# A two-layer graph network on 50,000 nodes, from 128-row tiles in rolled loops to a feature-major, unrolled form

## What was changed

The state is kept with features on the partitions: two halves of the nodes (and two halves of the slots) side by side, 64 partitions each, so that a tile of 128 x 512 floats holds 1,024 rows. Every weight becomes a 128 x 128 block-diagonal stationary operand with the same 64 x 64 block twice, and data is the moving operand, 512 columns at a time. The slots make 25 blocks (24.5 wide), the nodes 49 (48.75 wide). The node state of the second layer stays in SBUF (`hn`, 24,960 columns); rows are turned back by matmuls with the identity and stored for the gathers. Messages are five matmuls added up in one PSUM bank, of which four take the gathered state, unmasked and masked by type, and one the bias by a one-hot matrix; the sum over a segment is a multiply-add scan of VectorE along the columns. The gates of a slot block are six matmuls and an identity matmul, those of a node block three. Layernorm is done by matmuls with a centring and a mean matrix, and with Ln and Exp on ScalarE. The order is fixed on the host and unrolled: 99 jobs (source, node, destination blocks) make the first part; then three steps' node blocks (147) run ahead while GpSimd builds the table; then each step runs 25 slot blocks, with the remaining 98 node blocks put beside and between them. The scatter of the result is issued inside the last step, eight indirect DMAs behind every eight gathers.

The core of the diff (the first part, with its 99 jobs, is told below it):

```diff
+        jobs = []
+        for i in range(SBLK):
+            jobs += [("src", i), ("node", 2 * i), ("dst", i)]
+            if 2 * i + 1 < NSUB:
+                jobs.append(("node", 2 * i + 1))
...
+        AHEAD = 3
+        REST = 6
+        its = [(None, n) for n in range(AHEAD * NSUB)]
+        todo = AHEAD * NSUB
+        for k in range(STEPS):
+            for i in range(SBLK):
+                n = todo if i % 4 != 3 and todo < STEPS * NSUB else None
+                todo += n is not None
+                its.append((k * SBLK + i, n))
+            for _ in range(REST if k < STEPS - 1 else 0):
+                n = todo if todo < STEPS * NSUB else None
+                todo += n is not None
+                its.append((None, n))
+        assert todo == STEPS * NSUB
...
+            def step_gather(g):
+                k, i = g // SBLK, g % SBLK
+                if i == 0 and k:
+                    st_rs.wait_all(pool, k * SBLK)
+                    st_rn.wait_all(pool, k * NSUB)
+                q_x.wait(pool, g - 4)
+                for q in range(tiles_in[i]):
+                    g_st.mark(gather(gring[g % 4][:, q * D:(q + 1) * D], state[k][:, :], src_row, 8 * i + q), g)
...
+                if LAST + i + 4 < STEPS * SBLK:
+                    step_gather(LAST + i + 4)
+                b_row.wait(pool, row_turn["s", LAST + i])
+                for q in range(tiles_in[i]):
+                    f_sc.mark(pool.indirect_dma_start(out=out[:, :],
+                                                      out_offset=bass.IndirectOffsetOnAxis(ap=own_q[:, 8 * i + q:8 * i + q + 1], axis=0),
+                                                      in_=rows_s[(LAST + i) % 3][:, q * D:(q + 1) * D], in_offset=None,
+                                                      bounds_check=N - 1, oob_is_err=False), i)
+            f_sc.wait_all(pool, SBLK)
...
+                    w = width(g % SBLK, SCOL)
+                    b_x.wait(dve, g)
+                    ld_code.wait(dve, g)
+                    q_m.wait(dve, g - 1)
+                    for e in range(3):
+                        w_mask.mark(V.scalar_tensor_tensor(xe[e][:, 0:w], code_b[g % 3][:, 0:w], float(e + 1), xe0[g % 2][:, 0:w],
+                                                           ALU.is_equal, ALU.mult))
+                g = s_at(t - 1)
...
+                    i, w = g % SBLK, width(g % SBLK, SCOL)
+                    ld_code.wait(dve, g)
+                    q_m.wait(dve, g)
+                    q_ga.wait(dve, g - 2)
+                    w_scan.wait(dve, g - 1)
+                    ins = V.tensor_tensor_scan(acc[g % 2][:, 0:w], flag_b[g % 3][:, 0:w], ps[:, MB, 0:w],
+                                               acc[(g - 1) % 2][:, W - 1:W] if i else 0.0, ALU.mult, ALU.add)
+                    if i == 0:
+                        link(ins)
+                        ins = V.memset(acc[g % 2][D:P, 0:PADS], 0.0)
+                    if i == SBLK - 1:
...
-                def messages(i):
-                    a_ev.wait(pe, at(i))
-                    a_msg.wait(pe, at(i) - 1)
-                    for j in range(Q):
-                        last = nc.tensor.matmul(psf[:, 512 + j * 256:768 + j * 256], hT[:, j * P:(j + 1) * P], wl[:, :],
-                                                start=True, stop=True)
-                    one(a_mm, at(i), last)
...
-                def tile_sums(i):
-                    a_res.wait(pe, at(i))
-                    a_sum.wait(pe, at(i) - 1)
-                    one(a_agg, at(i), sums(i, D, 3))
...
-                def gates_nodes(u):
-                    def body(i):
-                        b_ev.wait(pe, at(i), u + 1)
-                        if u == 0:
-                            b_pre.wait(pe, at(i) - 1, 3)
-                            b_gate.begin(pe, at(i))
-                        else:
-                            b_pre.wait(pe, at(i), 1)
-                        for j in range(Q):
-                            last = nc.tensor.matmul(gates_b()[:, j, 0:3 * D], hT_b[:, (u * Q + j) * P:(u * Q + j + 1) * P],
-                                                    wh[:, :], start=True, stop=True)
-                        b_gate.mark(last)
-                    return body
-                pipeline(pe, NQ, [(3, gates_slots), (2, transpose_slots), (1, gates_nodes(0)), (0, transpose_nodes(0)),
-                                  (2, tile_sums), (1, messages), (0, transpose_src), (1, gates_nodes(1)), (0, transpose_nodes(1))], back=3)
...
+            v_h.wait(pe, NR - 1)
+            a_t.wait(pe, NR - 1)
+            fixes = 1
+            for t in turns:
+                g = s_at(t + 1)
+                if g is not None:
+                    g_st.wait(pe, g)
+                    b_x.wait(pe, g - 1)
+                    for u in pairs(width(g % SBLK, SCOL)):
+                        ins = mm(part(ps[:, XB, :], u), part(gring[g % 4], u), ident[:, :], start=True, stop=True)
+                    q_x.mark(ins)
+                g = s_at(t - 2)
+                if g is not None:
+                    w_hs.wait(pe, g)
+                    b_row.wait(pe, row_turn["s", g] - 1)
+                    if g >= LAST:
+                        ld_x1s.wait(pe, g - LAST)
+                    for u in pairs(width(g % SBLK, SCOL)):
+                        ins = mm(part(ps[:, TB, :], u), part(h_s[g % 4], u), ident[:, :], start=True, stop=g < LAST)
+                        if g >= LAST:
+                            ins = mm(part(ps[:, TB, :], u), part(x1_s[(g - LAST) % 3], u), ident[:, :], start=False, stop=True)
+                    q_t.mark(ins)
+                m = n_at(t - 2)
+                if m is not None:
+                    b, c, end = m % NSUB, m % NSUB * W, m >= (STEPS - 1) * NSUB
+                    w_hn.wait(pe, m)
+                    b_row.wait(pe, row_turn["n", m] - 1)
+                    if end:
+                        ld_x1n.wait(pe, b)
+                    for u in pairs(width(b, NCOL)):
+                        ins = mm(part(ps[:, TB, :], u), hn[:, c + u * P:c + (u + 1) * P], ident[:, :], start=True, stop=not end)
+                        if end:
+                            ins = mm(part(ps[:, TB, :], u), part(x1_n[b % 3], u), ident[:, :], start=False, stop=True)
+                    q_t.mark(ins)
+                g = s_at(t)
+                if g is not None:
+                    w = width(g % SBLK, SCOL)
+                    w_scan.wait(pe, g - 1)
+                    if g == LAST:
+                        pe.wait_ge(s_tailv, 1)
+                        mm(ps[0:PADS, MB, 0:1], flip[0:TAIL, P - PADS:P], tail_ids[:, 0:1], start=True, stop=True).then_inc(s_tailp, 1)
+                        pe.wait_ge(s_tailv, 2)
+                    ld_oh.wait(pe, g)
+                    b_x.wait(pe, g)
+                    mm(ps[:, MB, 0:w], blp[:, :], oh_b[g % 3][:, 0:w], start=True, stop=False)
+                    mm(ps[:, MB, 0:w], wt[:, M0, :], xe0[g % 2][:, 0:w], start=False, stop=False)
+                    for e in range(3):
+                        w_mask.wait(pe, g, e + 1)
+                        ins = mm(ps[:, MB, 0:w], wt[:, M1 + e, :], xe[e][:, 0:w], start=False, stop=e == 2)
+                    q_m.mark(ins)
+                g = s_at(t - 1)
+                if g is not None:
+                    w = width(g % SBLK, SCOL)
+                    w_ts.wait(pe, g)
+                    q_in.mark(mm(ps[:, INB, 0:w], ident[:, :], r_s[g % 2][:, 0:w], start=False, stop=True))
+                m = n_at(t + 1)
+                if m is not None:
+                    w, c = width(m % NSUB, NCOL), m % NSUB * W
+                    turn = gate_turn["n", m]
+                    w_hn.wait(pe, m - NSUB)
+                    b_r.wait(pe, turn - 1)
+                    q_r.mark(mm(ps[:, RB, 0:w], wt[:, HR, :], hn[:, c:c + w], start=True, stop=True))
+                    b_z.wait(pe, turn - 1)
+                    q_z.mark(mm(ps[:, ZB, 0:w], wt[:, HZ, :], hn[:, c:c + w], start=True, stop=True))
+                    w_tn.wait(pe, m - 1)
+                    q_hn.mark(mm(ps[:, HNB, 0:w], wt[:, HN, :], hn[:, c:c + w], start=True, stop=True))
+                g = s_at(t)
+                if g is not None:
+                    w, h = width(g % SBLK, SCOL), h_s[g % 4]
+                    turn = gate_turn["s", g]
+                    ld_h.wait(pe, g)
+                    b_r.wait(pe, turn - 1)
+                    mm(ps[:, RB, 0:w], wt[:, HR, :], h[:, 0:w], start=True, stop=False)
+                    b_z.wait(pe, turn - 1)
+                    mm(ps[:, ZB, 0:w], wt[:, HZ, :], h[:, 0:w], start=True, stop=False)
+                    w_ts.wait(pe, g - 1)
+                    q_hs.mark(mm(ps[:, HSB, 0:w], wt[:, HN, :], h[:, 0:w], start=True, stop=True))
+                    if g % SBLK == SBLK - 1:
+                        fixes += 1
+                        pe.wait_ge(s_fixin, fixes)
```

(146 more changed lines are left out.)

1706 lines of the change are left out of this document (680 added, 1026 removed).

## The program it belongs to

```python
def _layernorm(x, axis=-1, eps=1e-05):
    m = jnp.mean(x, axis=axis, keepdims=True)
    v = jnp.var(x, axis=axis, keepdims=True)
    return (x - m) / jnp.sqrt(v + eps)

# x (50000, 64); src, dst (25000,), sorted by dst; edge_attr (25000, 64); edge_type (25000,) of 0..3; all float32
def _L0_gnn_ref(nfeats, efeats, src, dst, W_msg_w, W_msg_b, W_apply_w, W_apply_b):
    m = jnp.concatenate([nfeats[src], efeats], axis=1) @ W_msg_w.T + W_msg_b
    agg = segment_sum(m, dst, N_NODES)
    deg = segment_sum(ones, dst, N_NODES)
    h_neigh = agg / jnp.maximum(deg, 1.0)[:, None]
    return relu(jnp.concatenate([nfeats, h_neigh], axis=1) @ W_apply_w.T + W_apply_b)

def _L1_gnn_ref(feat, W, b, w_ih, w_hh, b_ih, b_hh, src, dst, etypes):
    h = feat
    for _ in range(5):
        h_all = jnp.einsum('nd,ted->nte', h, W) + b       # 4 edge types
        a = segment_sum(h_all[src, etypes], dst, N_NODES)
        gi, gh = a @ w_ih.T + b_ih, h @ w_hh.T + b_hh
        r, z = sigmoid(i_r + h_r), sigmoid(i_z + h_z)     # thirds of gi and gh
        n = tanh(i_n + r * h_n)
        h = (1.0 - z) * n + z * h
    return h

h = maximum(_layernorm(x), 0.0)
x = x + _L0_gnn_ref(h, edge_attr, src, dst, ...)
h = maximum(_layernorm(x), 0.0)
return x + _L1_gnn_ref(h, ..., src, dst, edge_type)
```

## Where the time went without the edit

| | |
|---|---|
| median of 3 runs | 3904.77 us (3903.06 to 3909.43) |
| span of the profiled execution | 3902.9 us |
| TensorE busy | 3032.6 us, 78%, 19006 records |
| VectorE busy | 2753.5 us, 71% |
| ScalarE busy | 2050.6 us, 53% |
| GpSimd busy | 2028.1 us, 52%, 2073 instructions |
| DMA | 307.59 MB, mean 79 GB/s |
| mean granted TensorE clock | 0.945 of 2.4 GHz |

### Its profile

The page is one execution under the profiler, slowest core; times in us unless marked ns, Lnnn a source line. Parts: engine busy times, 40 slices in busy tenths (PEclk is TensorE's granted clock), DMA queues, the critical chain, the costliest instruction groups (busy, mean ns, idle before and its releaser), DMA issues. The chain is left out here.

```text
span 3902.9 us, 85065 instructions
## 1 busy us (share of the span) xinstructions
PE 3032.6 (78%) x19006; PEld 2582.3 (66%) x19006; DVE 2753.5 (71%) x7574; ACT 2050.6 (53%) x4558; POOL 2028.1 (52%) x2073
## 2 busy tenths in 40 slices
PE   2457728888868899799997999989999899999000
PEld 2356627777757788688886888868888687777000
DVE  3568966666657788688886888868888788888100
ACT  1234413333356677577775777757777567776000
POOL 5667787777567752254432644316444073330676
PEclk9999999999999999899998999989999899999555
DMA  6554432222222232132221322213222232332110
GB/s 104 97 111 140 136 107 60 61 63 62 54 66 68 70 87 78 59 86 81 82 80 60 84 83 81 79 60 84 83 81 81 69 99 90 93 92 66 45 43 27
DMA packets 238579, 307.59 MB, mean 79 GB/s; under 512 B 58266, under 2 KB 146763, under 8 KB 238522
## 3 DMA queue, kind: packets, MB, share of 16 engines
q1 hardware_dynamic: 175770, 257.14, 22.0%
q0 software_dynamic: 62752, 49.80, 6.5%
HBM read 161.13 MB, written 147.51 MB: 79 GB/s over the span
## 5 line engine op out<-in xcount | busy, mean ns | idle before, releaser
L576 POOL DMA_INDIRECT rings<-state,idx_st x980 | 986.1, 1006 | 892.1 <-ACT stage L625 612.1
L1376 PE MATMUL ps<-wh,shared 128*128 128x192 f32 x3920 | 728.5, 329 | 0.0
L1376 PEld LDWEIGHTS ps<-wh,shared 128*128 128x128 f32 x3920 | 635.5, 193 | 0.6
L1363 PE MATMUL ps<-wg,stack 128*128 128x256 f32 x1960 | 565.5, 391 | 12.9 <-DVE stack L1154 12.8
L1241 PE MATMUL ps<-ident,stage 128*64 128x128 f32 x2546 | 444.8, 308 | 110.8 <-ACT stage L625 63.4
L1348 PE MATMUL ps<-wl,hT 128*128 128x256 f32 x1960 | 488.9, 392 | 0.0
L1241 PEld LDWEIGHTS ps<-ident,stage 128*64 128x64 f32 x2546 | 312.9, 128 | 196.2 <-issue 123.3
L1348 PEld LDWEIGHTS ps<-wl,hT 128*128 128x128 f32 x1960 | 353.0, 190 | 60.1
L754 ACT ACTIVATE shared<-ps 128x512 f32<-128x512 f32 x490 | 290.8, 593 | 184.7 <-PE ps L1376 184.7
L1363 PEld LDWEIGHTS ps<-wg,stack 128*128 128x128 f32 x1960 | 300.9, 194 | 115.2 <-DVE stack L1154 13.9
L1279 PE MATMUL ps<-same,parts 128*64 (+3 forms) x3528 | 281.7, 236 | 101.9 <-DVE parts L1110 85.7
(11 more groups left out here) (132 smaller groups left out, 5773.4 us busy)
## 6 DMA issues: line engine op xcount, KB each, us to landing
nring<-state SPq DMA_DIRECT2D x240, 256.0 KB
state<-hnew SPq DMA_DIRECT2D x192, 256.0 KB
state<-h_slot SPq DMA_DIRECT2D x245, 128.0 KB, 2.1
rings<-state,idx_st POOLq DMA_INDIRECT x980
state<-hnew SPq DMA_DIRECT2D x69, 192.0 KB
h_slot<-in_dst_row SPq DMA_DIRECT2D x14, 896.0 KB, 4.3
nring<-in_x SPq DMA_DIRECT2D x65, 192.0 KB
h_tab<-stage SPq DMA_DIRECT2D x65, 192.0 KB
```

The lines of the kernel that those rows point to most:

```text
L576: pool.indirect_dma_start(out=ring[:, t * D:(t + 1) * D], out_offset=None, in_=state[k][:, :], in_offset=bass.IndirectOffsetOnAxis(ap=idx_ ...
L1363: nc.tensor.matmul(o, stack[:, j * P:(j + 1) * P], wg[:, :], start=True, stop=False)
L1376: last = nc.tensor.matmul(gates_b()[:, j, 0:3 * D], hT_b[:, (u * Q + j) * P:(u * Q + j + 1) * P], wh[:, :], start=True, stop=True)
```

## Expected

TensorE was taken to bound the steps, GpSimd the last one. Start 70, first part 730, node blocks ahead 565, four steps 1620 and last step 510 make 3495 us; with the clock about 3550, range 3380 to 3780.

## Measured

Faster: a run takes 8.4% less time than it did.

The changed kernel takes 3577.49 us as the median of 4 runs (3576.28 to 3579.29), beside 3903.91 us for the kernel before (3900.55 to 3909.43): a ratio of 0.9159, 95% interval 0.9146 to 0.9172.

The account below looks back on a forecast made before the run.

Parts of the forecast that it names:

- A step's work on TensorE: A step with all node blocks: 24.5 slot blocks at 11.5 us, 48.75 node blocks at 3.5 us, 452 us of TensorE against 460.
- The float32 matmul of 512 columns: TensorE's large matmuls in slot and node blocks: 0.87 us each, from a measured 1.79 ns a column.
- Node blocks under the making of the table: Ahead of the steps: three steps' 147 node blocks run beside the table's making, 3.85 us each with waits, 565 us.
- The first part: Before the node blocks that run ahead: 70 us to start, then 99 jobs at 7.3 us, 730 us.
- Four steps: The steps before the last: 24.5 slot and about 24.5 node blocks, 405 us each with the turning bank's switches, 1620 us.
- The last step: Last step with the scatter beside it: GpSimd's 392 gathers and scatters at 1.3 us, 510 us, above TensorE's 320.
- The clock: Dense stretches: granted clock a little under full, taking the sum from 3495 to about 3550 us.
- The other side: First part and node blocks ahead: TensorE at the early stages' pace, 4100 us in all; slower than before had 0.08.

## Afterwards

### Why the prediction was right, and where its terms were off

The main cause of the gain is the order of the work. The changed kernel leaves TensorE idle for 400 us where the kernel before left it idle for 870, while TensorE's busy time rose, from 3033 to 3178 us. So the gain of 326 us isn't less work for the engine that sets the time. It hangs on two overlaps: the node blocks of three steps run while GpSimd builds the table, and the scatter of the result runs beside the last step. The changed kernel takes 3577 us. With the node blocks put back into the steps it takes 4078, with the scatter put back behind the last step 3665, and with both put back 4219. The kernel before takes 3904 (3914 on the chip of those runs). In this kernel the two overlaps are worth some 640 us together, and without them the rest of the rewrite is some 305 us slower than the kernel before. Put back alone, the node blocks cost 501 us and the scatter 88; some 50 us come only with both.

Those 305 us aren't shown to be the price of the new layout. Most of them stand ahead of the steps: with both overlaps undone the first messages come at 1361 us, in the kernel before at 1096; from there the five steps take 2591 us against 2554, and the scatter behind them 266 against 253. And ahead of the steps the order differs too. GpSimd makes the table in two passes of indirect DMAs (times in ns, then first and last start in us). The kernel before starts them at 29 us, beside its first stage, has 112 of the second pass done ahead of the steps, and makes the rest beside its first step:

```profile
L494 POOL DMA_INDIRECT node_row<-val_st,idx_st x196: 973/978/1360, 28.8 to 327.5; - x196
L506 POOL DMA_INDIRECT val_st<-node_row,idx_st x196: 947/953/7437, 331.3 to 1320.0; - x196
```

The changed kernel starts them when all gathers of its first part are issued:

```profile
L502 POOL DMA_INDIRECT node_row<-row_ids,own_q x196: 982/985/7077, 821.3 to 1094.8; - x196
L482 POOL DMA_INDIRECT src_row<-node_row,src_q x196: 941/1117/1438, 1098.7 to 1370.2; - x196
```

With only 12 node blocks ahead this left TensorE busy for 51 of 452 us (window, its us, busy time of PE, PEld, DVE, ACT and POOL, granted clock, DMA share, GB/s):

```profile
905.00:1357.00 452.00, 51.49 (x171) 29.22 (x172) 40.15 (x51) 32.48 (x51) 338.57 (x344) 0.55 0.08 11
```

So the node blocks fill, for the most part, a hole that the rewrite itself had opened, by the place that it gave the table in GpSimd's queue. An estimate: GpSimd has 784 indirect DMAs ahead of the steps, some 1020 us at 1.3 us each, so with the table made beside the first part some 300 us of the 1357 could go. No run has that order, so whether the new layout by itself is slower or faster than the old one stays open.

Point by point:

- **A step's work on TensorE changes little.** The forecast summed 452 us of TensorE for a step with all node blocks, beside 460 that it read for the kernel before. Measured in the new form with all of them in the step: 474 to 477 us, in a step of 515 to 518; before, 462 in one of 496. So the prediction's claim that TensorE stays the bound of a step, with about as much to do, was right: VectorE lost 36% of its busy time and ScalarE 32%, the instructions fell from 85,065 to 37,331, and a step got no shorter by it, as TensorE and not they set its length. The size was off by 5%. The float32 matmul of 512 columns was taken at 0.87 us, though the rate quoted for it, 1.79 ns a column, gives 0.92; the value taken was the better one. It took 0.86 us from start to start, as these lines of the timeline of the run with both overlaps undone show (start us, us; two records for each matmul):

```profile
2013.39 1.02 PE L1093 MATMUL ps<-work,wt 128*128 128x512 f32 x2
2014.25 1.02 PE L1095 MATMUL ps<-work,wt 128*128 128x512 f32 x2
2015.11 1.02 PE L1101 MATMUL ps<-work,wt 128*128 128x512 f32 x2
```

- **Node blocks under the making of the table.** Forecast 565 us for 147 blocks at 3.85 us each, measured 521, 3.5 us each: TensorE was busy 517 of them. The waits that were added to each block weren't there. In the changed kernel the time in which GpSimd makes the table would otherwise be lost to TensorE, as the window above shows. As a gain over the kernel before it counts for less, since that kernel made most of its table beside other work.
- **The first part.** Forecast 800 us with the start (99 jobs at 7.3 us are 723 and not the 730 that were written), measured 905. This is the term that failed by most. I counted TensorE's matmuls for the 99 jobs and gave VectorE no place in the sum. In the 25 turns of a source block VectorE runs a reciprocal of 512 columns in 3.3 us, in front of the copy and the normalisation that TensorE's next matmul needs:

```profile
402.18 3.33 DVE L750 RECIPROCAL nwork<-work 128x512 f32<-128x512 f32 x1
...
407.57 1.10 PE L929 MATMUL ps<-work,wt 128*128 128x512 f32 x2 [3.19 <-DVE work L774]
```

  With the reciprocal and the product behind it moved to the end of the turn, and nothing else, that part ended at 793 us and the kernel took 3462 us. VectorE is busy only 42% of this part, so its share didn't show the wait; the order inside one turn did. Of the 112 us, 78 are waits for VectorE and 31 a slower pace of TensorE that went with them. The Trainium skill, "VectorE: DVE Perf Modes", section "First, the fixed hardware budget", says that a reciprocal is an iterative divide with a repeat count of 8. The trace agrees in direction: 3.26 us as the mean of the 25, against 0.68 for a product of the same 512 columns, 4.8 times as long.
- **Four steps.** Forecast 1620 us, measured 1657. Waits for the one PSUM bank through which rows are turned back were foreseen and are there (14.6 us in a step of 406). What the sum left out is that the node blocks of the final pass, which fall into the third and fourth step, also turn the first layer's result and add it, four more 128-column matmuls a block. The first two steps take 405 and 406 us; the second, third and fourth are, by window:

```profile
1831.00:2237.00 406.00, 382.16 (x1318) 205.81 (x1317) 206.27 (x302) 142.87 (x225) 196.03 (x196) 0.99 0.32 91
2237.00:2662.00 425.00, 405.87 (x1520) 229.18 (x1519) 206.78 (x302) 142.88 (x225) 198.21 (x198) 0.99 0.34 101
2662.00:3083.00 421.00, 394.33 (x1486) 222.88 (x1485) 199.25 (x293) 137.32 (x217) 194.28 (x195) 0.99 0.34 101
```

  The third and fourth are 35 us longer together than two of the first kind, nearly the whole miss of 37.
- **The last step.** Forecast 510 us by GpSimd's 392 indirect DMAs at 1.3 us each, measured 495. GpSimd is what bounds it: with the scatter put behind the step the same matmuls took 317 us.
- **The clock.** 55 us were set aside for a clock under full in the dense stretches. It was granted at 0.99 in them, so they weren't needed there. It was lower where TensorE had gaps: 0.95 in the first part, and 0.83 in the last step, where GpSimd sets the time and not TensorE.
- **The other side**, TensorE at the slow pace of the early stages of the kernel before (421 ns for a transpose against 274) and 4100 us in all, did not come: the 128-column matmuls of the first part took 276 ns on average. Why those stages were slow isn't read from the granted clock: it stands at 1.00 in the kernel before up to 1083 us, slow transposes and all. Nor can its mean be trusted there, 0.945 in that profile and 0.876 to 0.879 in seven executions on the other chip, in nearly the same time.

The total was hit (3550 forecast, 3577 measured, inside 3380 to 3780) in part because errors met: the first part 105 us too short; the node blocks, the last step and the clock allowance 44, 15 and 55 us too long; the four steps 37 us too short. That they nearly cancel is luck.

What stays open is how the old form would do with the new order, and how the new form would do with the table made beside the first part. No run shows that the feature-major layout is needed for the new order. The node state of the new form lies in SBUF, so that node blocks can run ahead without loading anything; the old form with its node passes ahead wasn't tried.

### What to carry to other kernels

When a rewrite changes both the form of the work and its order, undo the order alone: here the rewrite without its two overlaps was 8% slower than the kernel before, and with them 8% faster, as work that doesn't depend on the gathers was put where TensorE would have waited for GpSimd. What is left after such an undoing still holds every other choice of order, here the table behind the first part, so it isn't the form alone. Add up the bounding engine's work for each stage, and ask which stages leave that engine idle; then look for work that depends on nothing in that stage. In an unrolled pipeline in which every engine runs its turn in a fixed order, put a long instruction whose result is needed late at the end of the turn: a reciprocal of 3.3 us, 25 times in front of two 0.7 us instructions that TensorE waited for, cost some 115 us of 3577.

### What the runs showed of the hardware

- In the first part TensorE had gaps of about 3.2 us once in four jobs. From 50 us on the granted clock there was 0.96 with them and 1.00 without. The busy time of the same matmuls over the whole part changed from 738 to 707 us, so these gaps cost more than their own length. Not each of them did: behind one at 335 us the next matmuls of 512 columns took 2.04 and 1.91 us, behind one as long, at 408 us (shown above), 1.10 and 1.02.

```profile
335.38 2.04 PE L929 MATMUL ps<-work,wt 128*128 128x512 f32 x2 [3.19 <-DVE work L774]
337.21 1.91 PE L936 MATMUL ps<-work,wt 128*128 128x512 f32 x2
```

- The multiply-add scan of VectorE took 1.26 us for 512 columns, against 0.68 for an elementwise instruction of the same width on two tensors and a number. The Trainium skill, "DVE: opcode table, instruction layouts, handler registers and perf-mode slots", section "6. Datapath and trigger behaviour", has the built-in scan at half throughput, and the trace agrees with 1.85 times. It cost nothing here; the 25 scans of a step are 31 us on an engine that is busy 206 of 406 us.
- An indirect DMA of 128 rows holds GpSimd for about 1.0 us whatever it moves, rows of 256 bytes or single words (means of 949 to 1086 ns by group), and 0.3 us of issue stand between two of them, in loops and unrolled code alike. The single words that are looked up in the table had a median of 1.12 us beside node blocks and of 0.94 in the run that has next to none there. By an estimate of 1.29 us each, 1,960 of them are 2,530 us of the changed kernel's GpSimd, the next bound behind TensorE's 3178.
